# The lane scan's factors, running sums and exponentials in a PSUM bank

## The chip, the cores and the metric

One Trainium2 chip, one core. The metric is the device time of one execution in microseconds. VectorE is called DVE here, ScalarE ACT, TensorE PE, GpSimd POOL and SyncE SP, as in the profile's rows.

## The reference

Three blocks follow one another on x of 16 x 750 x 64. The third holds the part that the change touches: a graph attention over M = 16 x 735 nodes and 262,144 random edges, which picks the experts of a small mixture.

```python
h = _L0_tok_ref(...)                       # convolution of 16 taps
h = h + _L0_attn_ref(_layernorm(h), ...)   # two recurrences: h = tanh(h @ A.T + bx), 735 steps each
h = h + _L0_ffn_ref(_layernorm(h), ...)
# in the last one, with src and dst the edges plus a loop on every node:
h = (x_flat @ W_gat).reshape(M, HEADS, NUM_EXPERTS)
e = leaky_relu((h * att_src).sum(-1)[src] + (h * att_dst).sum(-1)[dst], 0.2)
ee = jnp.exp(e - segment_max(e, dst)[dst])
alpha = ee / (segment_sum(ee, dst)[dst] + 1e-16)
agg = segment_sum(h[src] * alpha[:, :, None], dst) + b_gat
# layer norm of agg, mean over heads, top 2 of 4 experts, softmax of the two;
# every expert: gelu(x @ W1 + b1) @ W2 + b2, weighted by its gate
```

## The kernel before

It runs in three stages.

In the first (to about 1160 us) PE and ACT step through the two recurrences, 46 chunks of 16 time steps, with the convolution and the layer norms woven in between. Beside them DVE sorts the edges by destination, with turns through PSUM bank 7, and POOL fetches windows of the sorted keys (L662, `area<-keys`) and scatters each node's own attention term to the place where its run of edges starts (L670, `starts<-rows`). A planner sets how many side steps are taken behind each time step; bank 7 belongs to the sort and to what follows from it until the end of this stage.

The second stage is the lane scan. The sorted edges lie in 128 lanes, one a partition. A round handles 16 edges of every lane, in two halves of CC = 8 (`k` = 0, 1) with two sets of buffers. The number of rounds is read from the data at run time, 67 here, so 134 halves. For each half:

- POOL issues eight indirect gathers (L692 the first, L696 the other seven), each of which fetches one row of `node_rows` per partition into `gathered` by the indices in `ix_st`. L692 alone waits, for the semaphore of that half's indices. The indices of a half's next use are copied into `ix_st` by DVE (L1403) once the present rows are used, so with two sets POOL can issue one half while DVE works on the other.
- DVE, in `scan` (L1362 on), prepares the lane's flags (`keep`, `adv`, `ex`, `pen`), carries each node's term along the run (`fil`), and waits for the eight gathers. It forms the scores (`sc_e`, `ex`), scans the running maximum (`mx`, L1383), and writes the arguments of two sets of exponentials, `arg`.
- ACT takes the exponentials, `pex` (L798, 64 columns).
- DVE copies the one set to `mul` (L1396, 160 columns), the other to `add` (L1397, L1398, times the gathered rows), stores the next indices (L1403), and scans the weighted running sums: `run = mul * run + add` over 180 columns (L1405, 4 heads x 5 sums x 9). It copies the sums to `dump` (L1410), which SP stores to `states` in DRAM.

In the first 46 rounds the expert products run beside this on PE and ACT (L1840 to L1851, L803 to L825), in banks 0 to 6; ACT takes its exponentials between them and loads the table of its function each time it changes.

The third stage merges. The lanes' maxima are broadcast by four matmuls against the identity (L1858, into bank 7) and read by DVE (L1453); POOL gathers each node's final state (L706, `ends`), and DVE, with ACT, normalises, gates and adds.

Each engine has one queue, and its instructions run in the order in which they are written. `did`, `link` and `last` count DVE's steps on a semaphore of its own: `link` waits for the instruction before the next is started, `did` does not. `mul` and `run` are set to zero once, by two memsets in the prologue (L1198, L1202).

Of the kernel before, what the change touches and what calls it, by code (L numbers as in the profile page):

```python
# [11 lines left out]
def audio_tower_program(nc, x_t, params, edges, out):  # L12
# [22 lines left out]
    P = 128  # L35
# [10 lines left out]
    HEADS, EXPERTS = 4, 4  # L46
# [6 lines left out]
    CC = 8  # L53
    PER = 2 * CC
    LOOP_A = NCH
# [21 lines left out]
    with ctx:  # L77
        def sb(name, shape, dt=fp32):
            return ctx.enter_context(nc.sbuf_tensor(name, shape, dt))

        def sem(name):
            return ctx.enter_context(nc.semaphore(name))
# [54 lines left out]
        IX = sb("lane_src", [P, RL + PER], u32)  # L137

        PAR_N = sum(n for _, n in PARAMS)
        PAR = sb("params", [P, PAR_N])  # L140
        par, par_at = {}, 0
# [22 lines left out]
        ident = sb("ident", [P, P])  # L164
# [48 lines left out]
        ex = sb("ex", [P, HEADS, CC + 1])  # L213
        mx = sb("mx", [P, HEADS, CC + 1])
        arg = sb("arg", [P, 2, 2, HEADS, CC])
        pex = sb("pex", [P, 2, 2, HEADS, CC])
        mul = sb("mul", [P, HEADS, 5, CC + 1])
        add = sb("add", [P, HEADS, 5, CC + 1])
        run = sb("run", [P, HEADS, 5, CC + 1])
        dump = sb("dump", [P, 2, CC, ST])  # L220


# [10 lines left out]
        lane_mg = sb("lane_mg", [P, 3, HEADS])  # L233
# [25 lines left out]
        back = [XT[:, 0:PW], XT[:, PW:2 * PW], AREA[:, 0:PW], XT[:, 0:PW]]  # L259

        bank = [ctx.enter_context(nc.psum_tensor(f"bank{k}", [P, 512], fp32)) for k in range(8)]

# [101 lines left out]
        s_ek = sem("expert_kept")  # L366
# [13 lines left out]
        class Steps:  # L380
# [4 lines left out]
            def did(self, ins):  # L385
                ins.then_inc(self.sem, 1)
                self.n += 1
                return ins
# [23 lines left out]
        def chunk_of(stage, i):  # L412
            c = i + AHEAD[stage]
            return c if 0 <= c < NCH else None
# [445 lines left out]
        def _(dve):  # L860
            me = Steps(dve, s_dve)
            link, did = me.link, me.did
# [332 lines left out]
            did(dve.memset(ones[:, :], 1.0))  # L1195
            did(dve.memset(mean128[:, :], 1.0 / H))
            did(dve.memset(XT[C:P, XC - B:XC], 0.0))
            did(dve.memset(mul[:, :, :, :], 0.0))  # L1198
            did(dve.memset(keep[:, :, :], 0.0))
            did(dve.memset(fil[:, :, :], 0.0))  # L1200
            did(dve.memset(mx[:, :, :], NONE))
            did(dve.memset(run[:, :, :, :], 0.0))  # L1202
            did(dve.memset(smpL[:, NS:NS + 1], 0.0))
            for e in range(EXPERTS):
                did(dve.memset(order[:, e:e + 1], float(EXPERTS - e)))
# [128 lines left out]
            for i in range(FIRST, LAST + 1):  # L1334
                for j in range(STEPS):
                    if j == 0:
                        c = chunk_of("h1", i)
# [15 lines left out]

            me.last()
            did(dve.memset(IX[:, RL:RL + PER], 0))
            me.last()
            dve.wait_ge(s_init, 8)
            rounds = dve.value_load(rounds_i[0:1, 0:1], min_val=N_MIN, max_val=N_MAX)
# [61 lines left out]
            link, did = end.link, end.did  # L1420
# [27 lines left out]


            dve.wait_ge(s_lmb, 1)  # L1450
            spread = bank[7][:, :].rearrange("p (h n) -> p h n", h=HEADS)
            for k, eq in ((1, eq_last), (3, eq_first)):
                link(dve.tensor_tensor(out=lane_m[:, :, :], in0=spread,  # L1453
                                       in1=eq[:, :].unsqueeze(1).to_broadcast([P, HEADS, P]), op=ALU.add))
# [118 lines left out]
            p = PIECES - 1  # L1573
# [8 lines left out]
        def _(pe):  # L1582
            mm = nc.tensor.matmul
# [235 lines left out]
            for i in range(FIRST, LAST + 1):  # L1819
                for j in range(STEPS):  # L1820
                    steps = more = 0
                    for l, stage in ((0, "l0"), (1, "l1")):
                        c = chunk_of(stage, i)
# [13 lines left out]
            with pe.Fori(0, LOOP_A) as c:  # L1837
                pe.wait_ge(s_hst, c + 1)
                for q in range(2):
                    last = nc.tensor.transpose(bank[6][:, q * P:(q + 1) * P], turned_in[:, q * P:(q + 1) * P], ident[:, :])  # L1840
# [6 lines left out]
                for q in range(2):  # L1847
                    for e in range(EXPERTS):
                        mm(bank[4 + q][:, e * C:(e + 1) * C], hid[:, e, q * P:(q + 1) * P], w2s[:, e, :],  # L1849
                           start=True, stop=False)  # L1850
                        last = mm(bank[4 + q][:, e * C:(e + 1) * C], ones[0:1, :], b2row[:, e * C:(e + 1) * C],  # L1851
                                  start=False, stop=True)
                    last.then_inc(s_ep, 1)


            pe.wait_ge(s_lm, 1)
            for h in range(HEADS):
                last = mm(bank[7][:, h * P:(h + 1) * P], lane_mg[:, 0, h:h + 1].to_broadcast([P, P]), ident[:, :],  # L1858
                          start=True, stop=True)
            last.then_inc(s_lmb, 1)  # L1860
            pe.wait_ge(s_lsum, 1)
# [62 lines left out]
```

## Time and profile before

| what | us |
|---|---|
| median of 3 timed runs | 2747.66 |
| their range | 2745.8 to 2753.72 |
| the profiled execution | 2756.61 |
| its span, first instruction to last | 2754.9 |
| first gather of the lane scan starts | 1182.02 |
| last gather of the lane scan starts | 2563.90 |
| POOL busy / DVE busy / PE busy / ACT busy | 1862.4 / 1469.5 / 1766.2 / 886.0 |
| granted TensorE clock, mean over the span | 0.691 |

The span is cut in three by the ends of the scan loop. In the timeline a row has the start in us, the duration in us, engine, line, operation, output and inputs, and in brackets how long the engine was idle before it and what ended that. `POOL ... DMA_INDIRECT` is the time that GpSimd takes to issue one indirect transfer, not the transfer's own.

### The profile page before, as it was taken

How to read it: one execution, taken by the hardware profiler on the slowest of the kernel's cores; microseconds unless marked ns; L12 is line 12 of the kernel's file. 1: busy time of each engine (PE TensorE's matmuls, PEld its weight loads, DVE VectorE, ACT ScalarE, POOL GpSimd, SP SyncE). 2: the span in 40 equal slices, each digit the busy share in tenths (PEclk: the TensorE clock that was granted, in tenths of full speed). 3: DMA queues.
4: the chain of work that ended last, by engine and by line, in shares of the span. 5: the costliest groups of instructions: out<-in, count | busy, mean ns of one | idle time of the engine just before them, and what ended most of it. 6: DMA issues, size and time to landing. Idle time of an engine off the chain costs nothing.

```text
span 2754.9 us, 31884 instructions
## 1 busy us (share of the span) xinstructions
PE 1766.2 (64%) x8140; PEld 1307.2 (47%) x8140; DVE 1469.5 (53%) x4217; ACT 886.0 (32%) x2782; POOL 1862.4 (68%) x1845
## 2 busy tenths in 40 slices
PE   2799999999999999647777767777767000000000
PEld 2577777777777777335544545544545000000000
DVE  7899777688756555623333333333333333333378
ACT  0244555455544444123233233233233000000054
POOL 3877555575257567777777777777777777777672
PEclk9899999899999998755555555555555555555555
DMA  5450000000100000011111111111111111111422
GB/s 144 205 242 1 2 2 2 2 2 1 34 11 13 10 12 12 9 24 30 31 35 29 31 34 30 31 35 29 31 33 31 23 20 18 20 20 18 160 64 36
DMA packets 123361, 104.54 MB, mean 38 GB/s; under 512 B 72868, under 2 KB 111871, under 8 KB 118015
## 3 DMA queue, kind: packets, MB, share of 16 engines
q1 hardware_dynamic: 69919, 72.80, 8.1%
q0 software_dynamic: 46288, 16.47, 6.9%
q10 hardware_dynamic: 7056, 14.02, 1.4%
q8 instruction: 53, 0.87, 0.1%
q14 instruction: 45, 0.37, 0.0%
HBM read 41.52 MB, written 61.57 MB: 37 GB/s over the span
## 4 chain that ended last, share of the span: by engine, by line
PE 32%; POOL 28%; DVE 16%; issue 14%; DMA 8%; ACT 1%; POOLq 0%; DVEq 0%; ACTq 0%; SPq 0%
POOL gathered L696 21%; PE bank L1667 9%; DMA gathered<-node_rows,ix_st 8%; PE bank L1754 5%; PE bank L1740 3%; PE bank L1721 3%; POOL ends L706 3%; PE bank L1655 2%; DVE keys_a L919 2%; DVE keys_b L919 2%; POOL gathered L692 2%; PE bank L1699 1%; PE bank L1614 1%; PE bank L1680 1%; DVE add L1398 1%
## 5 line engine op out<-in xcount | busy, mean ns | idle before, releaser
L696 POOL DMA_INDIRECT gathered<-node_rows,ix_st x938 | 907.1, 967 | 300.5 <-issue 273.4
L741 ACT ACTIVATE ring<-bank,cols 128x16 f32<-128x16 f32 x1472 | 366.2, 274 | 515.5 <-PE bank L1667 495.2
L1667 PEld LDWEIGHTS bank<-ring,params 128*128 128x128 f32 x2940 | 433.2, 195 | 107.1 <-ACT ring L741 65.2
L1379 DVE TENSOR_TENSOR sc_e<-gathered,fil 128x32 f32<-128x32 f32 x134 | 28.8, 215 | 796.4 <-DMA gathered<-node_rows,ix_st 796.4
L1667 PE MATMUL bank<-ring,params 128*128 128x16 f32 x2940 | 420.2, 254 | 0.0
L1844 PE MATMUL bank<-XT,params 128*128 x368 | 217.5, 695 | 172.9 <-ACT area L816 172.9
L662 POOL DMA_INDIRECT area<-keys,line x184 | 188.1, 1022 | 137.3 <-DVE line L1026 83.3
L1858 PE MATMUL bank<-ident,lane_mg 128*128 128x128 f32 x8 | 2.1, 441 | 428.4 <-DVE lane_mg L1422 428.4
L1849 PE MATMUL bank<-params,area 128*128 128x64 f32 x736 | 253.2, 448 | 29.5 <-ACT area L816 29.5
L628 POOL TENSOR_TENSOR ring<-ring 128x256 f32<-128x256 f32 x93 | 97.5, 1049 | 246.2 <-DVE ring L1290 241.3
L1851 PE MATMUL bank<-params,ones 1*128 1x64 f32 x736 | 252.2, 444 | 0.0
L1754 PE MATMUL bank<-XT,wr 128*128 128x256 f32 x736 | 243.9, 429 | 12.4 <-DVE ring L1288 7.8
L1849 PEld LDWEIGHTS bank<-params,area 128*128 128x128 f32 x736 | 184.3, 311 | 100.3 <-issue 62.4
L1844 PEld LDWEIGHTS bank<-XT,params 128*128 128x128 f32 x368 | 94.5, 317 | 272.4 <-ACT area L816 272.4
L1858 PEld LDWEIGHTS bank<-ident,lane_mg 128*128 128x128 f32 x8 | 1.8, 327 | 428.6 <-DVE lane_mg L1422 428.6
L798 ACT ACTIVATE pex<-arg 128x64 f32<-128x64 f32 x134 | 34.3, 256 | 530.6 <-DVE arg L1390 529.7
L1851 PEld LDWEIGHTS bank<-params,ones 1*128 1x128 f32 x736 | 183.1, 308 | 43.3
L692 POOL DMA_INDIRECT gathered<-node_rows,ix_st x134 | 134.7, 1005 | 40.8 <-issue 40.8
L1740 PE MATMUL bank<-ring,select 128*128 128x256 f32 x368 | 130.6, 439 | 36.9 <-POOL ring L636 23.0
L816 ACT ACTIVATE area<-bank,params 128x256 f32<-128x256 f32 x184 | 87.2, 474 | 181.7 <-PE bank L1844 181.1
L822 ACT ACTIVATE area<-bank 128x256 f32<-128x256 f32 x92 | 35.3, 384 | 305.3 <-PE bank L1851 305.3
L1754 PEld LDWEIGHTS bank<-XT,wr 128*128 128x128 f32 x736 | 122.6, 200 | 18.7 <-issue 13.7
(387 smaller groups left out, 3471.2 us busy)
## 6 DMA issues: line engine op xcount, KB each, us to landing
states<-lane_src SPq DMA_DIRECT2D x24, 1024.0 KB, 25.5
gathered<-node_rows,ix_st POOLq DMA_INDIRECT x1072, 2.4
states<-dump SPq DMA_DIRECT2D x136, 96.0 KB, 2.0
experts_out<-area ACTq DMA_DIRECT2D x47, 256.0 KB
XT<-experts_out SPq DMA_DIRECT2D x3, 2944.0 KB, 10.2
starts<-lane_src SPq DMA_DIRECT2D x4, 1024.0 KB, 7.1
area<-keys,line POOLq DMA_INDIRECT x184, 2.4
area<-experts_out SPq DMA_DIRECT2D x1, 2944.0 KB, 23.9
```

The costliest lines, as they stand in the source:

```text
L628: roots_by.link(pool.tensor_tensor(out=X2, in0=X1, in1=X1, op=ALU.mult))
L662: pool.indirect_dma_start(win[:, k % 4, n, :], None, keys_lines, bass.IndirectOffsetOnAxis(ap=line[:, k, n:n + 1], axis=0))\
L692: pool.indirect_dma_start(G[:, k, 0, :], None, table, bass.IndirectOffsetOnAxis(ap=ix_st[:, k, 0:1], axis=0), bounds_check=last_node, oob_ ...
L696: pool.indirect_dma_start(G[:, k, u, :], None, table, bass.IndirectOffsetOnAxis(ap=ix_st[:, k, u:u + 1], axis=0))\
L741: act.activation(hs[l][:, c % 3, j * B:(j + 1) * B], bank[STEP_BANK[l][c % 2]][:, j * B:(j + 1) * B], ACT.Tanh, bias=cols[:, B_B + l:B_B + ...
L919: did(dve.tensor_tensor(out=o, in0=a, in1=b, op=op))
L1667: mm(bank[STEP_BANK[l][c % 2]][:, j * B:(j + 1) * B], aw[:, l, :], before_, start=False, stop=True, skip_group_check=True)\
L1740: mm(to, select[:, k, :], nw[:, 3, :], start=True, stop=True).then_inc(s_rb[k], 1)
L1754: last = mm(bank[2][:, 0:W], wr[:, tap, :], XT[:, c * W + 2 * tap * B:c * W + 2 * tap * B + W], start=(tap == 0), stop=(tap == TAPS // 2 - 1))
L1844: mm(bank[e][:, 0:W], w1s[:, e, :], XT[:, ds(c * W, W)], start=True, stop=True).then_inc(s_hidp, 1)
L1849: mm(bank[4 + q][:, e * C:(e + 1) * C], hid[:, e, q * P:(q + 1) * P], w2s[:, e, :], start=True, stop=False)
L1851: last = mm(bank[4 + q][:, e * C:(e + 1) * C], ones[0:1, :], b2row[:, e * C:(e + 1) * C], start=False, stop=True)
```

## The change

`mul`, `run` and `pex` are no longer tensors in SBUF but views of PSUM bank 7: 180 + 180 + 128 of its 512 columns. `add`, `arg`, `mx` and the others stay in SBUF. The two memsets leave the prologue, where the sort still owns the bank, and come after it, right in front of the loop. The lanes' maxima are broadcast into bank 5, whose last reader is the copy of an expert output; PE waits for that copy.

```diff
         arg = sb("arg", [P, 2, 2, HEADS, CC])
-        pex = sb("pex", [P, 2, 2, HEADS, CC])
-        mul = sb("mul", [P, HEADS, 5, CC + 1])
         add = sb("add", [P, HEADS, 5, CC + 1])
-        run = sb("run", [P, HEADS, 5, CC + 1])
...
+        in_scan = HEADS * 5 * (CC + 1)
+        mul = bank[7][:, 0:in_scan].rearrange("p (h j c) -> p h j c", h=HEADS, j=5)
+        run = bank[7][:, in_scan:2 * in_scan].rearrange("p (h j c) -> p h j c", h=HEADS, j=5)
+        pex = bank[7][:, 2 * in_scan:2 * in_scan + 4 * HEADS * CC].rearrange("p (k a h c) -> p k a h c", k=2, a=2, h=HEADS)
...
-            did(dve.memset(mul[:, :, :, :], 0.0))
             did(dve.memset(keep[:, :, :], 0.0))
             did(dve.memset(fil[:, :, :], 0.0))
             did(dve.memset(mx[:, :, :], NONE))
-            did(dve.memset(run[:, :, :, :], 0.0))
...
             did(dve.memset(IX[:, RL:RL + PER], 0))
+            did(dve.memset(mul, 0.0))
+            did(dve.memset(run, 0.0))
             me.last()
...
-            spread = bank[7][:, :].rearrange("p (h n) -> p h n", h=HEADS)
+            spread = bank[5][:, :].rearrange("p (h n) -> p h n", h=HEADS)
...
+            pe.wait_ge(s_ek, 2 * LOOP_A + 2)
             pe.wait_ge(s_lm, 1)
             for h in range(HEADS):
-                last = mm(bank[7][:, h * P:(h + 1) * P], lane_mg[:, 0, h:h + 1].to_broadcast([P, P]), ident[:, :],
+                last = mm(bank[5][:, h * P:(h + 1) * P], lane_mg[:, 0, h:h + 1].to_broadcast([P, P]), ident[:, :],
```

On DVE, in the prologue before, the memsets of `mul` and `run` stand among the others:

```order
L1197 MEMSET XT 64x16
L1198 MEMSET mul 128x180
L1199 MEMSET keep 128x36
L1200 MEMSET fil 128x36
L1201 MEMSET mx 128x36
L1202 MEMSET run 128x180
L1203 MEMSET samples_low 128x1
```

On DVE between the first stage and the loop, with the change, they stand behind the memset of `lane_src`; the kernel's lines are two later there:

```order
L1173 TENSOR_TENSOR clamped<-hi,lo 128x92
L1355 MEMSET lane_src 128x16
L1356 MEMSET bank 128x180
L1357 MEMSET bank 128x180
L1360 TENSOR_LOAD rounds_i
```

Two memsets moved from the one place to the other. In the loop no instruction moves on any engine; on DVE around the index write the names change, before (a TENSOR_TENSOR_SCAN of the profile is called SCALAR_TENSOR_TENSOR here):

```order
L1396 COPY mul<-pex 128x20x8
L1397 COPY add<-pex 128x4x8
L1398 TENSOR_TENSOR add<-gathered,pex 128x4x4x8
L1403 ISA
L1403 TENSOR_SCALAR ix_st<-lane_src 128x8
L391 REGISTER_ALU
L1405 SCALAR_TENSOR_TENSOR run<-mul,add 128x180
L391 REGISTER_ALU
L1410 COPY dump<-run 128x8x20
```

and the same stretch of DVE with the change:

```order
L1398 COPY bank<-bank 128x20x8
L1399 COPY add<-bank 128x4x8
L1400 TENSOR_TENSOR add<-gathered,bank 128x4x4x8
L1405 ISA
L1405 TENSOR_SCALAR ix_st<-lane_src 128x8
L393 REGISTER_ALU
L1407 SCALAR_TENSOR_TENSOR bank<-bank,add 128x180
L393 REGISTER_ALU
L1412 COPY dump<-bank 128x8x20
```

Nothing changed places; where `mul`, `run` and `pex` stood, a bank stands.

## Rows read from the trace of the kernel before

**Rows 1.** The page: the span, and each engine's busy time.
```profile
span 2754.9 us, 31884 instructions
...
PE 1766.2 (64%) x8140; PEld 1307.2 (47%) x8140; DVE 1469.5 (53%) x4217; ACT 886.0 (32%) x2782; POOL 1862.4 (68%) x1845
```

**Rows 2.** The page's groups: output, input, count, busy us, mean ns, idle before.
```profile
L696 POOL DMA_INDIRECT gathered<-node_rows,ix_st x938 | 907.1, 967 | 300.5 <-issue 273.4
...
L692 POOL DMA_INDIRECT gathered<-node_rows,ix_st x134 | 134.7, 1005 | 40.8 <-issue 40.8
```

**Rows 3.** The page's chain of waits, shares of the span by line.
```profile
POOL gathered L696 21%; PE bank L1667 9%; DMA gathered<-node_rows,ix_st 8%; PE bank L1754 5%; PE bank L1740 3%; PE bank L1721 3%; POOL ends L706 3%; PE bank L1655 2%; DVE keys_a L919 2%; DVE keys_b L919 2%; POOL gathered L692 2%; PE bank L1699 1%; PE bank L1614 1%; PE bank L1680 1%; DVE add L1398 1%
```

**Rows 4.** Line L696: durations, and what ended POOL's idle time, us and times.
```profile
L696 POOL DMA_INDIRECT gathered<-node_rows,ix_st x938: 940/944/1239, 1183.3 to 2563.9; - x188
...
  DVE ix_st L1403: 27.1, 89
```

**Rows 5.** Timeline of DVE and POOL around one index write.
```profile
2517.41 0.17 DVE L1403 TENSOR_SCALAR ix_st<-lane_src 128x8 uint32 x1
2517.53 0.53 DVE L1405 TENSOR_TENSOR_SCAN run<-mul,add 128x180 f32<-128x180 f32 x1
2517.66 1.16 POOL L696 DMA_INDIRECT gathered<-node_rows,ix_st  x1 [0.30 <-DVE ix_st L1403]
2518.10 0.30 DVE L1410 COPY dump<-run 128x160 f32<-128x160 f32 x1
```

**Rows 6.** The same stretch one half-round earlier.
```profile
2507.56 0.60 DVE L1405 TENSOR_TENSOR_SCAN run<-mul,add 128x180 f32<-128x180 f32 x1
2507.60 0.94 POOL L696 DMA_INDIRECT gathered<-node_rows,ix_st  x1 [0.30 <-issue]
2508.20 0.41 DVE L1410 COPY dump<-run 128x160 f32<-128x160 f32 x1
```

**Rows 7.** POOL's timeline: long gathers, rows behind pauses, a first gather.
```profile
1195.92 1.23 POOL L696 DMA_INDIRECT gathered<-node_rows,ix_st  x1 [0.30 <-issue]
...
1328.09 0.95 POOL L696 DMA_INDIRECT gathered<-node_rows,ix_st  x1 [1.97 <-issue]
...
2484.82 0.95 POOL L696 DMA_INDIRECT gathered<-node_rows,ix_st  x1 [2.04 <-issue]
...
2524.12 1.01 POOL L692 DMA_INDIRECT gathered<-node_rows,ix_st  x1 [0.30 <-issue]
...
2558.77 1.07 POOL L696 DMA_INDIRECT gathered<-node_rows,ix_st  x1 [0.31 <-issue]
```

**Rows 8.** Timeline of DVE and POOL at three places in the first stage.
```profile
959.44 0.42 DVE L1328 TENSOR_TENSOR ring<-ring,bank 128x256 f32<-128x256 f32 x1 [0.60 <-PE bank L1740]
959.52 0.94 POOL L662 DMA_INDIRECT area<-keys,line  x1 [0.30 <-issue]
...
975.62 0.42 DVE L1296 TENSOR_TENSOR ring<-ring 128x256 f32<-128x256 f32 x1
975.78 1.08 POOL L662 DMA_INDIRECT area<-keys,line  x1 [0.30 <-issue]
...
1110.92 1.16 POOL L670 DMA_INDIRECT starts<-rows,place  x1 [0.30 <-issue]
...
1111.42 0.54 DVE L1057 TENSOR_SCALAR area<-area 128x736 int32<-128x736 int32 x1
```

**Rows 9.** DVE's groups by form.
```profile
L1410 DVE COPY dump<-run 128x160 f32<-128x160 f32 x134 | 42.6, 318 | 4.6
...
L1396 DVE COPY mul<-pex 128x160 f32<-128x160 f32 x134 | 32.6, 244 | 29.9 <-ACT pex L798 29.9
...
L1288 DVE TENSOR_SCALAR ring<-bank 128x256 f32<-128x256 f32 x54 | 22.7, 421 | 21.7 <-PE bank L1721 15.5 <-POOL ring L636 5.5
...
L1290 DVE TENSOR_SCALAR ring<-ring 128x256 int32<-128x256 int32 x54 | 16.3, 302 | 1.9
```

**Rows 10.** The chain of waits in the prologue, start us, us, what.
```profile
33.89 0.21 DVE mul L1198
```

## Prediction, written before the change was run

> **What bounds the kernel now.** I read the busy shares first [rows 1]: GpSimd (POOL) is the busiest engine, 1862.4 of 2754.9 us, but the average mixes three stages. The page's groups show where it works [rows 2]: 938 + 134 = 1072 indirect gathers of `node_rows` into `gathered`, 8 for each of the 134 half-rounds of the lane scan (67 rounds). They run from 1182 to 2565 us, half of the span. The chain of waits gives these gathers and their landings about 30% [rows 3]; it runs through the landing, the scan on VectorE (DVE) and the index write back to a gather, and reads as if the scan's length counted. The code and the timeline say otherwise. Only the first gather of eight (L692) waits for an index write. L692 at 2524.12 [rows 7] uses the indices written at 2517.41 to 2517.58 [rows 5]: they have been ready for 6.5 us. The 89 gathers for which the view of line L696 names `ix_st` as releaser [rows 4] are not even waiting instructions: their idle time, 27.1 us / 89, is the same 0.30 us as everywhere. So the loop is bound by GpSimd issuing gathers back to back: 7 x (0.944 + 0.30) + 1.005 + 0.30 = 10.01 us a half-round, x134 = 1342 us. Two things come on top. Nine pauses, the first and the last of them 1.97 and 2.04 us instead of 0.30 [rows 7], are about 15 us. And gathers that take too long: the mean of L696 is 967 ns where its median is 944 [rows 2, 4], 938 x 0.023 = 21.6 us. Sum 1378, measured 1383.
>
> **What makes gathers long.** Once per half-round one gather starts just after the index write, while DVE runs the scan L1405. 105 such gathers take over 1.00 us; the first takes 1.23, the last 1.07 [rows 7]. At 2517.66 a gather starts 0.13 us after the scan's start and takes 1.16 us, ending 0.76 us after the scan ends (2518.82 against 2518.06) [rows 5]. At 2507.60 the gather starts only 0.04 us after the scan: it takes 0.94, and now the scan is long, 0.60 instead of 0.53, and the copy behind it 0.41 instead of 0.30 [rows 6]. Whoever is first goes on, the other is held: a shared access to SBUF. What kind of DVE instruction holds it, the earlier stage shows. The gather at 959.52 starts 0.08 us into a TENSOR_TENSOR with one input in a PSUM bank: 0.94. The gather at 975.78 starts 0.16 us into one of the same shape and length with both inputs in SBUF: 1.08 [rows 8]. Some 70 gathers between 860 and 1160 us start inside a DVE instruction; of those inside a two-input instruction with a bank input one alone is long, at 1110.92, and it meets something else 0.5 us later, a 736-column tensor_scalar in SBUF [rows 8]; of those inside one with two SBUF inputs nearly all are long. L1405 reads `mul` and `add`, both in SBUF.
>
> The Trainium skill, SBUF — State Buffer, "Who interferes with whom", says that GpSimd has only VectorE's second port pair and that an instruction with two SBUF inputs contends with a GpSimd instruction that reads SBUF, while one with at most one SBUF input and outside the two-port modes does not. By that rule the trace agrees.
>
> **The change, part by part.**
> 1. *The scan's operands.* `mul` and `run` move to bank 7, `add` stays in SBUF; L1405 now has one SBUF input, the form of the gather at 959.52. The copy `dump<-run`, itself stretched in rows 6, reads a bank as well. I take the long gathers away: up to -21.6 us. I leave 2 us: short two-input instructions (L1372, L1379) stay in SBUF and can still graze a gather, and the gather, starting earlier relative to DVE's work, meets the small copies `keep`, `adv` and `ex`. Term: -19.6, bounds -21.6 and 0 (nothing removed). In a run where every one of 134 were as late as the worst, 1.24 - 0.94, the stalls would be 40 us; that is the far bound below.
> 2. *Slower DVE instructions.* No row has a DVE output in PSUM or an ACT output in PSUM, so I bound them. A 256-column tensor_scalar takes 421 ns from a bank and 302 from SBUF [rows 9]: +119. For `mul<-pex`, 160 columns at 244 ns, the same slope gives +0.07 us; `dump<-run`, 318 ns, may stay. Six instructions before and behind the index write touch the bank; at +0.12 each, 0.7 us a half-round, at the other end -0.1 (the exponential's store nearer or quicker). All of it lies under the 6.5 us that L692's indices are early: 0 in the loop. Behind the loop DVE's last half-round leads to the last `states` store, which the first gather of `ends` waits for: once, +0.1 us, bounds -0.1 and +0.7. Without the cover, 134 x 0.1 to 0.7 = 13 to 94 us.
> 3. *The two memsets.* In the prologue they stand on the chain; the one shown is 0.21 us [rows 10], the other has its shape: -0.4. At their new place DVE then waits for `adr` and the first gathers to land; the chain there is GpSimd's `starts` scatters: 0, bounds 0 and +0.5.
> 4. *The lane broadcast.* Four matmuls into bank 5 with one more wait, for the expert stage's last copy, which the expert loop made after the 46th of 67 rounds. DVE does work that does not need the result in between, and the store of the last states keeps POOL's first gather of `ends` back anyway: 0.
>
> Sum: -19.6 + 0.1 - 0.4 = -19.9 us. The profiled execution took 2756.6 us, its span 2754.9 and 1.7 around it; it goes to 2736.7. That execution is 9.0 us above the median of the timed runs, 2747.7, and I take the term, which is a matter of phase in the loop, to be as large there: 2747.7 - 19.9 = 2728.
>
> **The rivals.**
> *The copies hold the gather, not the scan.* The long gathers also all end at a fixed time behind `dump<-run` (2518.40 to 2518.82), so in the loop alone the two can't be told apart. The copy now reads a bank, but `keep`, `adv` and `ex` stay. That a one-input SBUF instruction can hold a gather late in its course the gather at 1110.92 shows, but that one runs 0.54 us, the small copies 0.17. Taking half of the stalls as left: 2747.7 - 0.5 x 21.6 = 2737. Against it: the gather at 975.78 is held by the sum alone, with no copy ahead, and in rows 6 the copy is the one that is held. The Trainium skill, in the same section, tells of a probe in which tensor_copy stalled the issue of DMAs and tensor_tensor did not; the gather at 975.78 [rows 8] goes against its second half.
> *The scan keeps hold whatever memory its operands lie in*, since it is another instruction than those of rows 8; or the held gather only finds the next instruction. Then nothing of term 1 comes: 2747 to 2749. No row of a scan with a bank operand speaks either way.
> *The chain view is right and the scan's length counts* (slower). If each index write came late for its gather, the longer DVE chain would be paid 134 times: 134 x 0.1 = 13 us, 2747.7 + 13 = 2761, up to 2790 for 0.3. It decides only once the chain grows by more than 6.5 us, or if a wait of L692 is hidden in the 0.30 us; the constant 0.30 speaks against it.
> *A new meeting.* With the index write some 0.1 us later, its own 8-column copy (0.17 us) comes nearer to the same gather's start; at worst 0.04 us x 134 = 5 us of the gain is lost: 2733, inside the forecast's range.
>
> **How the numbers follow.** The forecast, 2720 to 2735: 0.76. Copies, 2736 to 2741: 0.08, half of it below the limit of 0.3% (8.2 us; about what a measurement of this kernel tells from no change), so faster than 2739.4. Scan holds anyway, 2744 to 2750: 0.09. Slower, 2756 and above: 0.05. Something within 0.3% that I have not named: 0.02. Faster 0.76 + 0.04 = 0.80, same 0.04 + 0.09 + 0.02 = 0.15, slower 0.05. The range takes the copies in and half of the case behind it: 2720 to 2744.
>
> **What would show it.** Right: the mean of the line of L696 within 3 ns of its median, 944; no gather of 1.1 us or more; the loop from the first gather to the last about 20 us shorter; the scan's row at its usual time in every half-round; L1396's successor near 0.32 us and nobody waiting for it. Wrong: the median of L696 itself moves; long gathers stay beside the scan, or appear beside `keep` and `adv`; L692 has idle time over 0.30 us released by `ix_st`, which would be the slower case.

## The result, and the profile after

The changed kernel takes 2732.14 us (median of 6 runs, 2724.97 to 2735.36), beside 2752.59 us for the kernel before on the same chip (6 runs, 2745.80 to 2756.78): ratio 0.9927, 95% interval 0.9909 to 0.9945. That is 20.4 us less. The prediction had 2728 us and 19.9 us less, from a median of 2747.66, which is a ratio of 0.9928.

The page of the profiled execution, which took 2724.97 us: the span, the engines' busy time, the chain of waits by line, and the groups of both gather lines (idle time before them is the last column).

```profile
span 2723.2 us, 31885 instructions
PE 1744.9 (64%) x8140; PEld 1291.6 (47%) x8140; DVE 1470.6 (54%) x4217; ACT 877.5 (32%) x2782; POOL 1842.8 (68%) x1845
POOL gathered L698 23%; PE bank L1669 9%; PE bank L1756 5%; POOL gathered L694 4%; PE bank L1742 3%; POOL ends L708 3%; PE bank L1723 3%; DVE keys_b L921 2%; DVE keys_a L921 2%; PE bank L1657 2%; DMA gathered<-node_rows,ix_st 1%; PE bank L1701 1%; PE bank L1851 1%; PE bank L1853 1%; PE bank L1616 1%
L698 POOL DMA_INDIRECT gathered<-node_rows,ix_st x938 | 886.1, 945 | 300.2 <-issue 294.1
L694 POOL DMA_INDIRECT gathered<-node_rows,ix_st x134 | 134.7, 1005 | 40.8 <-issue 40.8
```

L698 and L694 are L696 and L692 of before. Against [rows 2] the mean of a gather went from 967 to 945 ns, 21.0 us less in sum; the first gather of eight is as it was, and its idle time is 40.8 us / 134 = 0.30 us with `issue` as the only releaser. In the chain [rows 3] the landing of the gathers fell from 8% to 1% and the gathers' line rose from 21 to 23%, though the gathers became shorter. Why the chain now takes another route through the loop was not looked into; its shares had told nothing of what a shorter gather was worth.

The view of line L698: minimum, median and maximum, first and last start, and what ended the idle time.

```profile
L698 POOL DMA_INDIRECT gathered<-node_rows,ix_st x938: 938/944/979, 1172.2 to 2531.5; - x188
  issue: 294.1, 918
  DVE ix_st L1405: 6.1, 20
```

The longest took 979 ns where it was 1239 [rows 4]. From the first of these gathers to the last it is 1359.3 us, against 1380.6 before: 21.3 us less, of which the gathers themselves are 21.0.

One meeting in the timeline (start, duration). Where a gather met the scan before [rows 5, 6], one now starts 0.07 us into the scan L1407, and neither is longer for it.

```profile
2506.29 0.54 DVE L1407 TENSOR_TENSOR_SCAN bank<-bank,add 128x180 f32<-128x180 f32 x1
2506.36 0.94 POOL L698 DMA_INDIRECT gathered<-node_rows,ix_st  x1 [0.30 <-issue]
```

The gathers also fall otherwise on the scans than before, so meetings have to be compared with like ones. In the trace of the kernel before, 105 of the 938 gathers start 0.046 to 0.261 us into a scan, and all 105 are long, 1.02 to 1.24 us. In that of the changed kernel 45 start 0.053 to 0.139 us into one, and all 45 take 0.94 to 0.95 us.

The groups by form of four instructions that touch bank 7:

```profile
L1407 DVE TENSOR_TENSOR_SCAN bank<-bank,add 128x180 f32<-128x180 f32 x134 | 72.5, 541 | 0.0
L1398 DVE COPY bank<-bank 128x160 f32<-128x160 f32 x134 | 44.5, 332 | 41.6 <-ACT bank L800 41.6
L1412 DVE COPY dump<-bank 128x160 f32<-128x160 f32 x134 | 43.4, 324 | 4.6
L800 ACT ACTIVATE bank<-arg 128x64 f32<-128x64 f32 x134 | 30.3, 226 | 501.7 <-DVE arg L1392 501.7
```

The exponential in the kernel before:

```profile
L798 ACT ACTIVATE pex<-arg 128x64 f32<-128x64 f32 x134 | 34.3, 256 | 530.6 <-DVE arg L1390 529.7
```

The copy of the factors went from 244 to 332 ns [rows 9], the scan stayed at 542 to 541, the exponential went from 256 to 226 ns.

The two profiled spans, 2754.9 and 2723.2 us, differ by 31.7, more than the timed 20.4. The time from the first to the last of the 938 gathers is 21.3 us shorter; the first of them starts 11.1 us earlier, of which 0.4 are the prologue's chain and the rest lies in the first stage, which the change does not touch; the stretch behind the loop is 0.8 us longer. The length of the first stage differs between executions of whatever kernel, as the last section shows. So the profile of one execution against that of another is read by stage here, and the size of the effect from the timed runs.

### The profile page after: what moved, and what is told of

Same layout as the page of the kernel before. It is cut to its first block, busy times and chain, and to the rows that moved or that the text cites. A ratio compares the mean times of both kernels' runs of the same rounds, so it can differ in the third digit from the quotient of the medians.

```text
span 2723.2 us, 31885 instructions
## 1 busy us (share of the span) xinstructions
PE 1744.9 (64%) x8140; PEld 1291.6 (47%) x8140; DVE 1470.6 (54%) x4217; ACT 877.5 (32%) x2782; POOL 1842.8 (68%) x1845
## 4 chain that ended last, share of the span: by engine, by line
PE 33%; POOL 33%; issue 18%; DVE 12%; DMA 2%; ACT 1%; POOLq 0%; ACTq 0%; DVEq 0%; SPq 0%
POOL gathered L698 23%; PE bank L1669 9%; PE bank L1756 5%; POOL gathered L694 4%; PE bank L1742 3%; POOL ends L708 3%; PE bank L1723 3%; DVE keys_b L921 2%; DVE keys_a L921 2%; PE bank L1657 2%; DMA gathered<-node_rows,ix_st 1%; PE bank L1701 1%; PE bank L1851 1%; PE bank L1853 1%; PE bank L1616 1%
## 5 line engine op out<-in xcount | busy, mean ns | idle before, releaser
L698 POOL DMA_INDIRECT gathered<-node_rows,ix_st x938 | 886.1, 945 | 300.2 <-issue 294.1
L1669 PEld LDWEIGHTS bank<-ring,params 128*128 128x128 f32 x2940 | 424.9, 192 | 104.4 <-ACT ring L743 66.3
L1669 PE MATMUL bank<-ring,params 128*128 128x16 f32 x2940 | 413.6, 251 | 0.0
L664 POOL DMA_INDIRECT area<-keys,line x184 | 188.4, 1024 | 137.3 <-DVE line L1028 83.4
L800 ACT ACTIVATE bank<-arg 128x64 f32<-128x64 f32 x134 | 30.3, 226 | 501.7 <-DVE arg L1392 501.7
L694 POOL DMA_INDIRECT gathered<-node_rows,ix_st x134 | 134.7, 1005 | 40.8 <-issue 40.8
```

The source lines that it names most:

```text
L664: pool.indirect_dma_start(win[:, k % 4, n, :], None, keys_lines, bass.IndirectOffsetOnAxis(ap=line[:, k, n:n + 1], axis=0))\
L694: pool.indirect_dma_start(G[:, k, 0, :], None, table, bass.IndirectOffsetOnAxis(ap=ix_st[:, k, 0:1], axis=0), bounds_check=last_node, oob_ ...
L698: pool.indirect_dma_start(G[:, k, u, :], None, table, bass.IndirectOffsetOnAxis(ap=ix_st[:, k, u:u + 1], axis=0))\
L1669: mm(bank[STEP_BANK[l][c % 2]][:, j * B:(j + 1) * B], aw[:, l, :], before_, start=False, stop=True, skip_group_check=True)\
```

## The experiments

Theory A: a gather is held while VectorE uses the part of the path into SBUF that it shares with GpSimd, and the scan needs that part for its second SBUF input. Theory B, the prediction's first rival: the small copies around the scan hold the gather. In each table row the ratio is to the runs of the kernel before on the same chip, and the last two columns are the mean duration of the 938 gathers and the time from the first to the last of them. The kernel before took 2753.43 us beside the rows from "changed again" to "before, scan later", 2758.18 beside those from "extra sum, SBUF" to "extra copy, SBUF" and the first with the tail in banks, and 2752.35 beside the other three; so the times of different groups are not to be compared, only the ratios.

| kernel | us | ratio to before, interval | mean, ns | loop, us |
|---|---|---|---|---|
| before | 2752.59 | 1 | 967 | 1380.6 |
| changed | 2732.14 | 0.9927 (0.9909 to 0.9945) | 945 | 1359.3 |
| changed again | 2726.76 | 0.9913 (0.9891 to 0.9935) | 945 | 1359.8 |
| `mul` alone in the bank | 2731.26 | 0.9932 (0.9908 to 0.9955) | 946 | 1361.2 |
| `run`, `pex` alone | 2752.21 | 1.0003 (0.9983 to 1.0022) | 969 | 1382.0 |
| before, scan later | 2735.29 | 0.9931 (0.9909 to 0.9954) | 946 | 1360.1 |
| extra sum, SBUF | 2789.89 | 1.0123 (1.0094 to 1.0151) | 1009 | 1420.2 |
| extra sum, one input in a bank | 2734.94 | 0.9922 (0.9898 to 0.9946) | 946 | 1360.9 |
| extra copy, SBUF | 2796.18 | 1.0143 (1.0114 to 1.0172) | 1015 | 1425.1 |
| extra copy from a bank | 2734.85 | 0.9931 (0.9909 to 0.9952) | 944 | 1359.1 |
| changed, tail in banks | 2728.16 | 0.9896 (0.9873 to 0.9918) | 946 | 1361.5 |
| the same again | 2722.59 | 0.9896 (0.9881 to 0.9911) | 945 | 1359.5 |
| changed, beside it | 2730.97 | 0.9922 (0.9904 to 0.9940) | 944 | 1359.3 |

### One operand, or the other two

Of the three tensors only `mul` is an input of the scan. First it alone lies in bank 7:

```diff
+        pex = sb("pex", [P, 2, 2, HEADS, CC])
+        run = sb("run", [P, HEADS, 5, CC + 1])
...
-        run = bank[7][:, in_scan:2 * in_scan].rearrange("p (h j c) -> p h j c", h=HEADS, j=5)
-        pex = bank[7][:, 2 * in_scan:2 * in_scan + 4 * HEADS * CC].rearrange("p (k a h c) -> p k a h c", k=2, a=2, h=HEADS)
```

> Only the factors mul lie in the bank; run and pex stay in SBUF, and dump<-run is again a copy from SBUF to SBUF. The scan has one SBUF input. Theory A (the scan's second SBUF input holds the gather): all of the gain, ratio to before 0.9915 to 0.994, mean of the loop's seven later gathers within 3 ns of 944 and none over 1.05 us. Theory B (the copies behind the scan hold it): the copy dump<-run is unchanged, so at least half of the stalls stay: ratio 0.996 to 1.000, some 60 or more gathers over 1.05 us.

Then the other two lie in the bank and `mul` in SBUF:

```diff
+        mul = sb("mul", [P, HEADS, 5, CC + 1])
...
-        mul = bank[7][:, 0:in_scan].rearrange("p (h j c) -> p h j c", h=HEADS, j=5)
```

> run and pex lie in the bank, mul in SBUF: the scan has two SBUF inputs as before, and dump<-run reads the bank. Theory A: the stalls stay, ratio 0.996 to 1.001; the index write comes some 0.05 us later, so a few more gathers may start ahead of the scan, but at least 60 of 938 are over 1.05 us. Theory B: the gain is there, 0.9915 to 0.994, and hardly a gather is long.

By the timed runs `mul` alone gives the whole gain, and the other two give none. The timeline of the second kernel shows the same meeting as at 2506.36 above, a gather 0.07 us into the scan, with the scan's first input now in SBUF:

```profile
1256.83 0.54 DVE L1407 TENSOR_TENSOR_SCAN bank<-mul,add 128x180 f32<-128x180 f32 x1
1256.90 1.21 POOL L698 DMA_INDIRECT gathered<-node_rows,ix_st  x1 [0.30 <-issue]
1257.40 0.33 DVE L1412 COPY dump<-bank 128x160 f32<-128x160 f32 x1
```

The copy `dump` reads a bank here and the gather is held all the same; with `mul` alone in the bank `dump` and the small copies all lie in SBUF, and the longest gather takes 1.04 us. So Theory B falls for this kernel. That the scan's output lies in a bank does not help either; it is the second input from SBUF that counts. The prediction's second rival, that the scan holds the gather wherever its operands lie, is refuted by the kernel with `mul` alone: 48 of its gathers start 0.046 to 0.193 us into a scan, and none takes over 0.95 us.

`pex` has a small part all the same. With `mul` alone in the bank, the product `add<-gathered,pex` (L1400) has two SBUF inputs, and 18 gathers that start about 0.1 us into it take 1.01 to 1.04 us. The first of them:

```profile
1305.48 0.36 DVE L1400 TENSOR_TENSOR add<-gathered,pex 128x128 f32<-128x128 f32 x1
1305.60 1.02 POOL L698 DMA_INDIRECT gathered<-node_rows,ix_st  x1 [0.30 <-issue]
```

With `pex` in the bank no such gather is left. Its worth is about the 1.6 us by which the gathers' sum differs (887.7 against 886.1), too little for the timed runs to show.

The changed kernel ran once more beside these:

> The changed kernel once more, on the same chip as the three others: 0.991 to 0.9945 by every theory, as a measure beside which theirs are read.

### The same scan, at another moment

If a gather is held only when it starts in the scan, moving the scan should do as well as moving its operand. To the kernel before one instruction is added, between the index write and the scan, so that the scan comes 0.4 us later and both its inputs stay in SBUF. DVE does 52 us more work.

```diff
-            SCAN_STEPS = 15
+            SCAN_STEPS = 16
...
+                did(dve.memset(AREA[:, 0:400], 0.0))
```

> The kernel before, everything in SBUF, with one more DVE instruction in each half-round: a memset of 400 columns (about 0.42 us) between the index write and the scan. DVE has 134 x 0.42 = 56 us more to do, and the scan starts after the gather that it used to hold. Theory A: that gather goes first and the scan waits for it instead, ratio 0.9915 to 0.995, the scan's mean duration up by some 0.05 to 0.1 us. The reading of the chain of waits, by which DVE's length counts: slower, up to 1.02. Theory B (the copies hold): no gain, 0.998 to 1.003.

0.9931: the same gain. The groups and one meeting:

```profile
L696 POOL DMA_INDIRECT gathered<-node_rows,ix_st x938 | 887.0, 946 | 300.1 <-issue 282.2
L1404 DVE MEMSET area<- 128x400 f32 x134 | 52.5, 392 | 3.0
```

```profile
1276.08 0.53 DVE L1406 TENSOR_TENSOR_SCAN run<-mul,add 128x180 f32<-128x180 f32 x1
1276.46 0.95 POOL L696 DMA_INDIRECT gathered<-node_rows,ix_st  x1 [0.30 <-issue]
```

A gather that starts so late in the scan has nothing to wait for: the held one of [rows 5] ended 0.76 us after the scan's end, and this one would end 0.80 us after it anyway. The memset, which has no input, held none of the gathers that start inside it. One part of what was expected did not come: the scan was to be stretched by 0.05 to 0.1 us, as in [rows 6], and it has 533 ns on average, its bare time. Of the gathers ahead of a scan, 9 start 0.01 to 0.02 us before it, and those scans take up to 0.55 us; the others have started 0.28 us or more before it, and their scans are not stretched. That a gather needs the shared part only in its first moments is the likely reading.

### An instruction put in the way

The extra instruction stands ahead of the index write, about 0.9 us long, and its result is used by nobody. No other two-input instruction of the loop is as long. First both inputs lie in SBUF, then one in bank 7.

```diff
+        extra, extra_in = AREA[:, 0:720].rearrange("p (k c) -> p k c", k=2), AREA[:, 1000:1360]
...
+                did(dve.tensor_tensor(out=extra[:, :, :], in0=extra_in[:, :].unsqueeze(1).to_broadcast([P, 2, 360]),
+                                      in1=extra_in[:, :].unsqueeze(1).to_broadcast([P, 2, 360]), op=ALU.add))
```

> The changed kernel with an extra sum of 2 x 360 columns (about 0.155 + 720/960 = 0.905 us) on DVE in every half-round, right ahead of the index write, both inputs in SBUF, its result unused. It starts some 0.28 us before the third gather behind the landing. Theory A: that gather is held until 0.13 us before the sum's end, about 0.50 us each time, 134 x 0.50 = 67 us over the changed kernel: ratio to before 1.010 to 1.020. If only the scan instruction held gathers, the extra sum would cost nothing: 0.991 to 0.995.

```diff
-                did(dve.tensor_tensor(out=extra[:, :, :], in0=extra_in[:, :].unsqueeze(1).to_broadcast([P, 2, 360]),
+                did(dve.tensor_tensor(out=extra[:, :, :], in0=bank[7][:, 0:360].unsqueeze(1).to_broadcast([P, 2, 360]),
```

> The same extra sum with its first input in PSUM bank 7, the second in SBUF. Theory A: no gather is held, ratio to before 0.991 to 0.995, though DVE works 134 x 0.9 = 121 us more than in the changed kernel, as in e4. The reading by which DVE's length counts: 1.01 to 1.03 in both.

The groups of the gathers and of the sum, and one meeting, for the one kernel and then for the other:

```profile
L699 POOL DMA_INDIRECT gathered<-node_rows,ix_st x938 | 946.5, 1009 | 300.3 <-issue 297.0 <-DVE ix_st L1409 3.4
L1407 DVE TENSOR_TENSOR area<-area 128x720 f32<-128x720 f32 x134 | 121.6, 908 | 4.6
...
2506.56 0.91 DVE L1407 TENSOR_TENSOR area<-area 128x720 f32<-128x720 f32 x1
2506.77 1.52 POOL L699 DMA_INDIRECT gathered<-node_rows,ix_st  x1 [0.31 <-issue]
```

```profile
L699 POOL DMA_INDIRECT gathered<-node_rows,ix_st x938 | 887.1, 946 | 300.6 <-issue 281.4 <-DVE ix_st L1409 19.2
L1407 DVE TENSOR_TENSOR area<-bank,area 128x720 f32<-128x720 f32 x134 | 121.5, 907 | 4.7
...
2507.58 0.91 DVE L1407 TENSOR_TENSOR area<-bank,area 128x720 f32<-128x720 f32 x1
2507.92 0.94 POOL L699 DMA_INDIRECT gathered<-node_rows,ix_st  x1 [0.30 <-issue]
```

The sums are equally long, and their cost is not: 134 of them add 60.9 us to the changed kernel's loop (67 expected) with both inputs in SBUF, and 1.6 with one in the bank. The gathers' busy time went from 886.1 to 946.5 us, 60.4 of the 60.9; the loop paid for hardly anything but held gathers. In the other kernel DVE's chain from landing to index write is 0.91 us longer, and nobody waits for it. This settles the prediction's slower rival, that the length of that chain is paid: 0.91 x 134 = 122 us did not come.

The Trainium skill, SBUF — State Buffer, "Who interferes with whom", says that an instruction with at most one input in SBUF, outside the modes in which VectorE uses both ports, does not contend with GpSimd, and one with two does with GpSimd's reads. The 944 to 946 and the 1009 ns agree with both halves. Of the probe in the same section of the Trainium skill, in which a copy stalled the issue of DMAs and a sum did not, the second half does not hold here, where the transfers are indirect and take their indices from SBUF (`ix_st`); a plain transfer was not run. The first half is tried next.

### Copies

The same place, a copy of 1440 columns, source and destination in SBUF:

```diff
+                did(dve.tensor_copy(extra[:, :, :], extra_in[:, :, :]))
```

> In its place a copy of 2 x 720 columns from SBUF to SBUF, one input (about 0.155 + 720/960 = 0.905 us if it moves two columns a cycle, as the copies of the kernel before do by 0.24 us for 160). Whether such a copy holds a gather is what theory B rests on. If it holds it as the sum does: 1.010 to 1.020. If one SBUF input never holds a gather: 0.991 to 0.995. A 2048-column tensor_scalar in the first stage, behind whose start a gather took 2.12 us, lets me expect the first.

```profile
L700 POOL DMA_INDIRECT gathered<-node_rows,ix_st x938 | 951.9, 1015 | 300.1 <-issue 300.1
L1408 DVE COPY area<-area 128x1440 f32<-128x1440 f32 x134 | 123.4, 921 | 4.6
...
2504.22 0.91 DVE L1408 COPY area<-area 128x1440 f32<-128x1440 f32 x1
2504.51 1.43 POOL L700 DMA_INDIRECT gathered<-node_rows,ix_st  x1 [0.30 <-issue]
```

So a copy with one input holds a gather as the sum does; it moves 1440 columns in the time of 720 of the sum. And then a copy that reads bank 7:

```diff
+                did(dve.tensor_copy(extra[:, :, :], bank[7][:, 0:360].unsqueeze(1).to_broadcast([P, 2, 360])))
```

> The changed kernel with one more instruction of VectorE ahead of each index write: a copy of 2 x 360 columns from bank 7 into the work area (a few columns of it are other data; its result is used by nobody), 134 times some 0.8 to 0.9 us. The copy with source and destination in SBUF held the gathers and made the kernel 1.4% slower than before (mean of the gathers 1015 ns). Theory A (what holds a gather is VectorE's use of the path into SBUF that it shares with GpSimd, be it for a second input or for a copy at double rate; an operand in a bank takes away either): the mean of the gathers' line stays within 3 ns of 945, none over 1.1 us, the loop within 3 us of 1361, ratio to before 0.991 to 0.995. Theory B (copies hold gathers wherever their source lies, since their output goes to SBUF): gathers of 1.2 to 1.6 us again, mean near 1010, ratio 1.010 to 1.018.

```profile
L699 POOL DMA_INDIRECT gathered<-node_rows,ix_st x938 | 885.7, 944 | 300.4 <-issue 280.0
L1407 DVE COPY area<-bank 128x720 f32<-128x720 f32 x134 | 121.6, 907 | 4.6
```

Half the columns in the same time, and no gather held. So the first rival's mechanism is real, and was only not what held the gathers here: the copies `keep`, `adv` and `ex` stay in SBUF in the changed kernel and leave nothing in its 945 ns. An operand in a bank takes both away, the second input and the double rate. For the copy the two came together, the bank and the lower rate; which of them frees the gather was not separated.

The trace of the kernel before had shown this already, in its first stage. Its 10 gathers that start 0.05 us or more into a tensor_scalar with its input in SBUF, with 0.2 us or more of it to come, are all over 1.0 us, up to the 2.29 us at 938.59 inside one of 1.75 us (L994). So are all 30 that meet a tensor_tensor with two SBUF inputs in this way, but only one of the 21 that meet a tensor_scalar, tensor_tensor or scalar_tensor_tensor with an input in a bank. The prediction named one case of the first sort, the gather at 1110.92.

### The tail

Behind the loop three sums over `es` and `small` and the long sums of the expert outputs have two SBUF inputs, and GpSimd gathers `ends` beside them. In a version on top of the change the tail's exponentials go to banks 0 and 1, `small` to banks 2 to 4 in three parts, and the 2944-column sums are cut in pieces, so that what holds a gather is shorter.

```diff
-            act.activation(es[:, :, :, :].rearrange("p k n h -> p (k n h)"), es[:, :, :, :].rearrange("p k n h -> p (k n h)"),
-                           ACT.Exp).then_inc(s_bexp, 1)
+            for k in range(2):
+                act.activation(bank[k][:, 0:NB * HEADS], es[:, k].rearrange("p n h -> p (n h)"), ACT.Exp).then_inc(s_bexp, 1)
...
+            small_parts = [(0, 31), (31, 62), (62, NB)]
+            smalls = [bank[2 + k][:, 0:(b - a) * F].rearrange("p (n f) -> p n f", f=F) for k, (a, b) in enumerate(small_parts)]
...
-                link(dve.tensor_tensor(out=outs[:, :, 0:2, :], in0=outs[:, :, 0:2, :], in1=outs[:, :, 2:4, :], op=ALU.add))
...
+                for cuts in (((0, 6), (6, 12), (12, 18), (18, 23)) if p < PIECES - 1 else ((0, 23),)):
+                    n = slice(*cuts)
+                    did(dve.tensor_tensor(out=outs[:, n, 0:2, :], in0=outs[:, n, 0:2, :], in1=outs[:, n, 2:4, :], op=ALU.add))
```

> The changed kernel with the same means used in the merge behind the loop: the exponentials es and the products small lie in banks 0 to 4, so that three sums of 1472 columns have one SBUF input and hold no gather of ends (three gathers of 2.1 to 2.2 us instead of 1.0, 3.5 us in all), and the sums of the expert outputs of 2944 and 1472 columns are cut in pieces of a fourth and a half, between which a gather can start (3.87 us instead of 1.0 for one gather). Theory A: 3 to 10 us below the changed kernel, ratio to before 0.989 to 0.993. If the holding there costs nothing on the chain: as the changed kernel, 0.992 to 0.994.

It gave 2728.16 us, ratio 0.9896 (0.9873 to 0.9918), not to be told from the changed kernel's 0.9913 and 0.9927 with their intervals. It was run again beside it:

> The changed kernel with the tail's exponentials and partial sums in banks and the long sums of the expert outputs cut in pieces, again, now beside the changed kernel on one chip. Theory: the gathers of ends are held 10 to 12 us less in sum in the trace of before's tail (one of 3.87 us becomes 1.5 us twice over, three of 2.2 us become 1.4 or less), but only what stands on the path to the end counts, 2 to 6 us: ratio to before 0.001 to 0.002 lower than that of the changed kernel beside it. Rival: the end waits for something else, and the two ratios agree within 0.0005.

> The changed kernel as it is, beside the one with the tail in banks, on one chip: 0.990 to 0.995 of before. It is there so that the two can be compared.

The changed kernel 2730.97 us, 0.9922 (0.9904 to 0.9940); with the tail in banks 2722.59, 0.9896 (0.9881 to 0.9911). The group of the gathers of `ends` and some of the longest of them, the changed kernel first, then the other:

```profile
L708 POOL DMA_INDIRECT ends<-states,place x92 | 105.7, 1149 | 35.3 <-issue 27.7 <-DMA states<-dump 7.5
...
2552.98 2.18 POOL L708 DMA_INDIRECT ends<-states,place  x1 [0.30 <-issue]
2638.66 3.88 POOL L708 DMA_INDIRECT ends<-states,place  x1 [0.30 <-issue]
2677.10 3.68 POOL L708 DMA_INDIRECT ends<-states,place  x1 [0.30 <-issue]
```

```profile
L708 POOL DMA_INDIRECT ends<-states,place x92 | 98.6, 1072 | 35.4 <-issue 27.7 <-DMA states<-dump 7.6
...
2635.93 1.61 POOL L708 DMA_INDIRECT ends<-states,place  x1 [0.30 <-issue]
2641.31 2.22 POOL L708 DMA_INDIRECT ends<-states,place  x1 [0.30 <-issue]
```

The 92 gathers are 7.1 us shorter in sum, less than the 10 to 12 expected, and the time from the last gather of `node_rows` to the end of the span is 188.4 instead of 192.8 us (187.5 against 191.7 in the first pair of traces): 4.3 us, inside the 2 to 6 expected. By the timed runs it is 0.0026 of the time, 7 us, where 0.001 to 0.002 was expected, with intervals that overlap a little. So it is the fastest version here, by a few us more than the change; that the whole 0.0026 is real is not shown.

## Why the prediction was right, and where it was off

**The bound.** That GpSimd's own issue of gathers sets the loop, and not the chain through DVE, holds: 0.91 us more on that chain in each of 134 half-rounds cost 1.6 us in all.

**The stalls.** The term was -19.6 us, with 2 us left to small instructions. The gathers lost 21.0 us and the loop 21.3; what is left above the median, 886.1 - 938 x 0.944, is 0.6 us. The 2 us kept back were too many: the short two-input instructions that stay in SBUF hold hardly any gather, and the one that does where its inputs lie in SBUF, the product with `pex`, went to the bank with it, which the prediction did not name. The rule that was read from meetings in the first stage, on other instructions, held for the scan. As a rule it was incomplete, since it spoke of two SBUF inputs alone, while tensor_scalars and copies with one SBUF input hold gathers too; in this loop that changed nothing. Its "some 70" gathers between 860 and 1160 us are the 74 inside a two-input instruction; inside any instruction of DVE there are 119. Of the 49 inside one with two SBUF inputs 32 take over 1.0 us, which is less than "nearly all": the rule holds without exception for the tensor_tensors only where the gather starts 0.05 us or more into them and 0.2 us or more ahead of their end.

**The scan's row.** It was to be at its usual time in every half-round: it is in 132 of 134, and two scans take 0.58 and 0.67 us (see the last section).

**The slower instructions.** The copy of the factors was put at +0.07 us and took +0.088; `dump` +0.006; the exponential -0.03, inside the bound of -0.1; `adv<-adr`, of which the one at 1341.54 took 0.35 us beside a held gather in the kernel before, fell from 260 to 179 ns on average. The cover of 6.5 us was never touched.

**The memsets.** -0.4 us; in the chain of waits of the prologue the instruction behind them starts 0.40 us earlier. Its row before, and then with the change:

```profile
34.44 0.37 DVE params L1207
```

```profile
34.04 0.37 DVE params L1207
```

**The lane broadcast** and the tail's 0.1 us are below what these traces can tell: from the last gather of `node_rows` to the end it is 191.7, 192.6 and 192.8 us in the three traces of the changed kernel, 191.0 in that of the kernel before and 191.7 in that of the kernel before with the scan later.

**The sum.** 19.9 us less predicted, 20.4 measured. In the traces the term of the stalls was some 1.5 us too small (21.0 for 19.6, and 21.3 in the loop); the timed difference, whose interval is about 5 us wide each way, can't tell the one from the other. The time itself, 2732 against 2728, is higher because the median of the kernel before is 2752.6 us over six runs, and 2747.7 over the first three of them, which the prediction had. The prediction took its term over to that median unchanged, and that held: in each comparison the changed kernel was 20 to 27 us below the kernel before (20.4, 21.4, 26.7), while both moved together.

**The rivals.** Copies (2737): refuted for this loop, with the mechanism shown by the extra copy. Scan holds anyway (2747 to 2749): refuted by `mul` alone. Slower: refuted by the extra sum from a bank. A new meeting of the index write with its gather (2733): no trace of it, the longest gather has 0.98 us.

## What to carry to other kernels

Where one engine issues small DMAs back to back, compare the mean with the median of its instructions: the difference times the count was here what something else took from it, and the timeline around the long ones named the other instruction. An instruction of VectorE with two inputs in SBUF, or a copy at double rate, was made harmless by one operand in PSUM, and the scan by another moment as well; the slower copy cost nothing, as VectorE was not the bound. Find the cover first (here 6.5 us between an index write and its use) and do not take it from the shares of the chain of waits.

## What the runs showed of the hardware that was not expected

**Who is held is decided by hundredths of a us.** In the trace of the kernel before, the 18 gathers that start 0.013 to 0.043 us into the scan took 0.94 to 0.95 us and stretched the scan to 0.58 to 0.61, as in [rows 6]; the 105 that start 0.046 us or more into it, the latest at 0.261, were all held, and ended 0.75 to 0.76 us after it. The 9 that start at about 0.49 were not. Moving the scan by 0.4 us in the loop was worth the whole gain, with no change in its own length; that a move can cost as much was not run.

**A scan from a bank can be stretched as well.** In the kernel with the extra sum from a bank 37 of the 134 scans took 0.56 to 0.67 us instead of 0.54, all with a gather that starts 0.50 to 0.61 us after the scan's start; in that with the extra copy from a bank there are 46, in the changed kernel 2:

```profile
1195.32 0.41 DVE L1409 TENSOR_SCALAR ix_st<-lane_src 128x8 uint32 x1
1195.44 0.67 DVE L1411 TENSOR_TENSOR_SCAN bank<-bank,add 128x180 f32<-128x180 f32 x1
1196.05 0.94 POOL L699 DMA_INDIRECT gathered<-node_rows,ix_st  x1 [0.30 <-DVE ix_st L1409]
```

At 0.54 us the scan would have ended at 1195.98, ahead of the gather; the index write ahead of it, with its operands in SBUF, is stretched too (0.41 for 0.17). Since that gather was not held and DVE was not the bound, it cost nothing. Why a scan with one SBUF input is touched is open.

**Storing to a bank made the exponential shorter**: 64 columns took 226 ns, and 256 ns to SBUF. With `mul` alone in the bank it takes 254 ns, with `run` and `pex` 227: it goes with `pex`.

**The first stage differs between executions**, whatever the kernel. One view of the stretch 400 to 800 us, the kernel before first, then the changed one: busy time of PE, PE's weight loads, DVE, ACT, POOL; the granted clock of TensorE; DMA share and GB/s.

```profile
400.00:800.00 400.00, 397.76 (x2373) 313.17 (x2371) 295.89 (x360) 204.18 (x763) 203.97 (x197) 0.97 0.03 8
```

```profile
400.00:800.00 400.00, 397.79 (x2437) 313.02 (x2436) 302.63 (x378) 210.09 (x785) 206.99 (x200) 1.00 0.04 9
```

TensorE is busy throughout in both, with a granted clock of 0.97 of full speed (2.4 GHz) in the one and 1.00 in the other, and does 2373 and 2437 matmuls. Over the thirteen traces the clock of this stretch goes with the length of the stage: the first of the 938 gathers starts at 1172.2 to 1178.2 us in the four at 1.00 (the changed kernel's first trace, `mul` alone, `run` and `pex` alone, the extra sum from SBUF), at 1180.0 to 1182.2 in the five at 0.98, and at 1182.9 to 1184.2 in the four at 0.97, among them the kernel before and the changed kernel run again. What sets the clock of an execution is open.
